# Sixteen planes of x1 read from SBUF instead of from their DRAM copy, and issued before the last copies out; two statistics chunks loaded later

## The chip, the cores and the metric

One core of one Trainium2 chip. The metric is the device time of one launch in microseconds; the kernel before was timed three times.

## What is computed

The input x is (16, 64, 224, 224) in float32. Two layers follow each other, each with a residual:

```
x = x + conv3x3_masked(groupnorm(x))             # 32 groups of 2 channels, no affine part
y = groupnorm(x)
y[:, :16] = conv_31x1(conv_1x31(y[:, :16]))      # depthwise, with biases
x = x + gelu(conv_1x1(y))
```

The second layer needs the group norm statistics of the whole image after the first layer, and its two long depthwise filters touch only the first 16 channels ("planes").

## The kernel before

**Tiling.** An image is cut into its two halves of 112 rows. Partition `64 h + c` holds channel c of half h, so the tile `x1` [128, 112, 224] holds one whole image after layer 0. Work goes by chunks of 4 rows (`BL`), 28 per image (`CH`). The 16 images follow each other.

**Stages.** For image n the program has a short stage `between(n)` and a long one, `phase(n)`. `phase(n)` mixes layer 1 of image n (the 1x1 convolution, L629, its gelu, L459 and L461, the residual sum `add`, L857) chunk by chunk together with layer 0 of image n+1 (normalization L428 and L431, the remainder for the second half-precision operand on GpSimd L397, 3x3 convolution L601, `conv_out` L865 and L868 into `x1`, statistics L876) and with the group norm statistics of image n+2 (`chunk_stats`, L739, of chunks read once more from DRAM).

`between(n)` starts when the last `conv_out` of image n has been written:

- VectorE, with TensorE and GpSimd, turns the statistics into scale and shift: a chain of 15 small steps that ends with the copy to `bc` (L940); GpSimd's part is one power (L390).
- SyncE loads the 16 planes one by one into four slots of the tile `planes` (viewed as `zt`, [112, 4, 2, 224]); a plane has rows on partitions, so it has to be re-laid from its two partitions of `x1`. Before the change it comes from `s_dram`, a DRAM copy of the 16 channels that `save` (L238) has written during the stage ahead: `save` for two chunks at a time, and for the last two chunks alone, at the end of `phase`.
- ScalarE normalizes a plane (`plane_norm`, L502), TensorE filters it vertically (`vertical`, L702 and L704, which counts `va_done`), ScalarE copies it out (`plane_turn`, L508), TensorE filters it horizontally, VectorE adds the bias (`plane_out`, L947), and ScalarE issues its store into `d_dram` (`store_plane`, L512).
- Between them SyncE (half 0) and ScalarE (half 1) issue the loads of statistics chunks 0 to 13 of image n+2 (`load_stats`, L218). Chunks 12 and 13 go into the tile `xs`.

**Hand-over to the next phase.** When all planes are stored, SyncE loads the filtered channels of chunks 0 to 2 from `d_dram` over the same partitions of `x1` (`load_d`, L244), and the first 1x1 convolution can run. After it, `restore` (L253) brings the unfiltered channels of the chunk back from `s_dram` for the residual sum. So `s_dram` is needed in any case.

**What sets the order.** The order on each engine is written out by hand; semaphores connect the engines. DMAs of SyncE go out on one queue (q1), those of ScalarE on another (q10), in the order in which they stand there. Before the change the wait for all saves (`saved`) and the wait for the last statistics of image n+1 (their chunks use the same tile `planes`) stand ahead of the first plane. Planes 4 to 15 each wait for `va_done` of the plane four before, which had their slot.

**Loops.** 13 or 14 of the 16 images run in a hardware loop. `images` puts `between(n); phase(n)` in its body, so an engine jumps back after `phase` and ahead of `between`; `images_turned` puts `phase(n); between(n+1)` there, so the jump lies after `between`. SyncE and GpSimd use `images`, the others `images_turned`.

```
                for c in range(4):
                    load_plane(c)
                for c in range(SPLIT - 4):
                    sp.wait_ge(va_done, n * SPLIT + c + 1)
                    load_plane(c + 4)
                    if stats and c + 4 < PB:
                        load_stats(sp, n + 2, c + 4, (0,))
```

Of the kernel before, what the change touches and what calls it, by code (L numbers as in the profile page):

```python
# [16 lines left out]
def conv_preact_kernel(nc, x, w_co, w_ci, bias0, cmask, imask, k_v, k_h, b_h, b_v, w1t, b1,  # L17
# [5 lines left out]
    NI, C, H, W = x.shape  # L23
    HH = H // 2
    BL = 4
    CH = HH // BL
# [8 lines left out]
    SB, PB = 12, 8  # L35
# [13 lines left out]
    s_dram = nc.dram_tensor("s_x1_split", (SPLIT, H, W), F32, kind="Internal").ap()  # L49
# [3 lines left out]
    with ExitStack() as ctx:  # L53
# [6 lines left out]
        x1 = sb("x1", [P, HH, W])  # L60
# [41 lines left out]
        dt_, zt = work[0:HH], planes[0:HH]  # L102
# [129 lines left out]
        def _(sp):  # L232
# [14 lines left out]
            def restore(n, j):  # L247
# [3 lines left out]
                for h in range(2):  # L251
                    r = HH * h + BL * j
                    sp.dma_start(x1[C * h:C * h + SPLIT, BL * j:BL * j + BL, :], s_dram[:, r:r + BL, :]  # L253
                                 ).then_inc(r_in[j % 4], 16)

            def load_edge(m, h):
                sp.wait_ge(edge_z32[h], m)
                r = HH - h
                sp.dma_start(xe[halves[h], :], x[m][:, r, :]).then_inc(edge_in[h], 16)
# [52 lines left out]
            def phase(n, mix, conv, stats):  # L312
                m = n + 1
                ahead = SB if mix else SA0
                if mix:
                    for j in range(2):
                        restore(n, j)
                        load_d(j + 3)
                for j in range(CH):
                    if mix and j + 2 < CH:  # L320
                        restore(n, j + 2)
                    if mix:
                        store(sp, n, j, 0)
                        if j + 5 < CH:
                            load_d(j + 5)
                    if conv:
                        if j + 6 < CH:
                            load_x(sp, m, j + 6, (0,))
                        elif stats:
                            if j + 6 == CH:  # L330
                                load_edge(m + 1, 1)
                            load_x(sp, m + 1, j + 6 - CH, (0,))
                            if j == CH - 1:
                                load_edge(m + 1, 0)
                    if stats and j + ahead + 2 < CH:
                        load_stats(sp, m + 1, j + ahead + 2, (0,))
                    if conv and j == CH - 1:
                        save(m, j - 1, 1)
                        save(m, j, 1)
                    elif conv and j and j % 2 == 0:  # L340
                        save(m, j - 2, 2)
                    if not mix and j == 1:
                        skew_out()
                    if not mix and j == 3:
                        toe_back()

            def between(n, conv, stats):
                if stats:
                    for k in range(2):
                        load_stats(sp, n + 2, k, (0,))  # L350
                    for u in (0, 1):
                        sp.wait_ge(o_out[u], 1 + 32 * OU * n)
                    for k in range(2, 4):
                        load_stats(sp, n + 2, k, (0,))
                sp.wait_ge(saved, (n + 1) * 16 * (CH + 2))

                if conv:
                    sp.wait_ge(stat_used, (n + 2) * CH + 3)

                def load_plane(c):  # L360
                    sp.dma_start(zt[:, c % 4], s_dram[c:c + 1].rearrange("a (m p) w -> p (a m) w", m=2)
                                 ).then_inc(zt_in[c % 4], 16)

                for c in range(4):
                    load_plane(c)
                for c in range(SPLIT - 4):
                    sp.wait_ge(va_done, n * SPLIT + c + 1)
                    load_plane(c + 4)
                    if stats and c + 4 < PB:
                        load_stats(sp, n + 2, c + 4, (0,))  # L370
                if stats:
                    for k in range(PB, SB):
                        load_stats(sp, n + 2, k, (0,))
                if stats:
                    for k in range(SB, SB + 2):
                        load_stats(sp, n + 2, k, (0,))
                for u in range(4):
                    sp.wait_ge(d_out[u], 1 + (n + 1) * 16 * QS)
                for j in range(3):
                    load_d(j)  # L380
# [6 lines left out]
        def _(pool):  # L387
# [27 lines left out]
            def between(n, conv, stats):  # L415
                power(g2_step, G2_STEPS * n + 7, VE2, R02, g2_pow)

            images(pool, phase, between)

        @block.scalar  # L420
        def _(act):
# [28 lines left out]
            def phase(n, mix, conv, stats):  # L450
# [13 lines left out]

                if mix:
                    gelu(0)
                for j in range(CH):
                    if conv:
                        if j + 3 < CH:
# [19 lines left out]
            def between(n, conv, stats):  # L489
# [8 lines left out]
                act.wait_ge(g2_step, G2_STEPS * (n + 1))  # L498

                def plane_norm(c):  # L500
                    act.wait_ge(zt_in[c % 4], 16 * (QS * n + c // 4 + 1))
                    nc.scalar.activation(zt[:, c % 4], zt[:, c % 4], ACT.Identity, bias=bc[0:HH, c + SPLIT:c + SPLIT + 1],  # L502
                                         scale=bc[0:HH, c:c + 1]).then_inc(znorm, 1)

# [21 lines left out]
                        store_plane(c - 3)  # L526
                for c in range(SPLIT - 3, SPLIT):
                    store_plane(c)
                if stats:
                    for k in range(SB, SB + 2):  # L530
                        load_stats(act, n + 2, k, (1,))

            images_turned(act, phase, between)

# [471 lines left out]
```

## Time and profile before

| | |
|---|---|
| three runs, us | 3966.1, 3975.24, 3985.83 (median 3975.24) |
| the profiled execution | 3987.11 us, its span 3985.3 us |
| TensorE busy | 84% of the span, mean granted clock 0.924 |
| VectorE, ScalarE, GpSimd busy | 72%, 54%, 22% |
| DMA queues q1 (SyncE) and q10 (ScalarE) | 50.5% and 30.8% of the 16 engines' time |

The profile is of one execution. Its stretches repeat with each image; an image in the middle takes about 240 us, of which some 68 us lie between the end of the last `conv_out` and the first matmul of the next mix. All rows that follow a single image are of the same one, whose `between` begins at 979 us. Line numbers are those of the kernel before; the same instruction has another one after the change. Of the letters in the rows, PE is TensorE (PEld its weight loads), DVE VectorE, ACT ScalarE, POOL GpSimd, SP SyncE; SPq and ACTq are DMAs that this engine issues.

### The profile page before, as it was taken

The page shows a single profiled execution, that of the slowest core. Times are in us where ns is not written, and L with a number is a line of the kernel's source. Part 1 is how long each engine was busy: PE and PEld are TensorE (multiplying, and loading weights), DVE is VectorE, ACT ScalarE, POOL GpSimd, SP SyncE. Part 2 cuts the span into 40 slices and gives each one's busy share as a digit, 9 for nine tenths or more (in the row PEclk, how much of TensorE's full clock was granted, in tenths as well). Part 3 has the DMA queues.
Part 4 walks back from the last instruction along what each step waited for, and adds up shares of the span by engine and source line. Part 5 has one row for each costly group of instructions (what it writes and reads, how often), then busy time and mean ns, then how long its engine had stood idle before and what let it go on. Part 6 is the DMA issues. An engine that isn't in the chain of part 4 may idle for free.

```text
span 3985.3 us, 151540 instructions
## 1 busy us (share of the span) xinstructions
PE 3349.7 (84%) x60162; PEld 2482.7 (62%) x60162; DVE 2878.3 (72%) x4489; ACT 2162.6 (54%) x2834; POOL 879.0 (22%) x484
## 2 busy tenths in 40 slices
PE   1898969889797988979889798897979889798995
PEld 1575757656675766657656576566756756566670
DVE  5667959688595976858678586785958678595863
ACT  1335646465564655646555464655646556465655
POOL 0222313122131322313122121221313223131310
PEclk9998989989898998989989899898989989899995
DMA  9958889887887978889887798878879788896767
GB/s 220 222 131 247 232 214 261 218 245 220 223 248 209 260 212 236 230 212 254 214 241 220 200 256 217 237 222 223 249 209 259 206 242 229 210 260 186 207 175 200
DMA packets 422873, 892.69 MB, mean 224 GB/s; under 512 B 89412, under 2 KB 213444, under 8 KB 422084
## 3 DMA queue, kind: packets, MB, share of 16 engines
q1 hardware_dynamic: 256644, 532.41, 50.5%
q10 hardware_dynamic: 165440, 349.67, 30.8%
q8 instruction: 506, 8.29, 0.9%
q14 instruction: 283, 2.32, 0.2%
HBM read 569.77 MB, written 311.95 MB: 221 GB/s over the span
## 4 chain that ended last, share of the span: by engine, by line
PE 44%; DMA 18%; SPq 18%; issue 9%; DVE 7%; ACT 2%; ACTq 2%; DVEq 0%; POOL 0%; POOLq 0%
PE ps L601 31%; PE ps L629 6%; DMA x<-s_x_split 5%; SPq L253 4%; DMA gt<-in_x 4%; DMA planes<-s_x_split 4%; SPq L244 3%; PE ps L702 3%; PE ps L704 3%; DMA s_dw_out<-work 3%; SPq L238 3%; SPq L229 2%; DMA x<-s_dw_out 2%; SPq L224 2%; SPq L218 2%
## 5 line engine op out<-in xcount | busy, mean ns | idle before, releaser
L601 PE MATMUL ps<-zh,wt 64*64 64x448 f16 (+1 forms) x34560 | 1847.1, 341 | 59.5 <-DVE x L868 40.5
L601 PEld LDWEIGHTS ps<-zh,wt 64*64 64x64 f16 x34560 | 1223.1, 108 | 582.8 <-issue 277.7
L397 POOL TENSOR_TENSOR zl<-z,zh 128x896 f16<-128x896 f32 x448 | 861.9, 1924 | 2793.0 <-ACT z L431 2778.7
L601 PE MATMUL ps<-zl,wt 64*64 64x448 f16 (+1 forms) x17280 | 1082.5, 339 | 8.7 <-issue 8.7
L601 PEld LDWEIGHTS ps<-zl,wt 64*64 64x64 f16 x17280 | 645.4, 108 | 182.0 <-issue 14.1
L428 ACT ACTIVATE zh<-xt,v 128x896 f16<-128x896 f32 x448 | 509.3, 1137 | 453.7 <-PE ps L601 185.7
L629 PE MATMUL ps<-x,w1n 64*64 64x448 f32 x3584 | 487.4, 610 | 287.1 <-DMA x<-s_dw_out 186.4
L868 DVE SCALAR_TENSOR_TENSOR x<-ps,v,xt 64x448 f32<-64x448 f32 x896 | 611.5, 683 | 13.3
L857 DVE SCALAR_TENSOR_TENSOR gt<-gt,v,x 128x896 f32<-128x896 f32 x224 | 329.0, 1469 | 295.3 <-DMA x<-s_x_split 293.8
L876 DVE BATCH_NORM_STATS2 st<-x 128x6 f32<-128x448 f32 x896 | 516.5, 618 | 15.5
L431 ACT ACTIVATE z<-xt,v 128x896 f32<-128x896 f32 x448 | 501.6, 1120 | 0.0
L857 DVE SCALAR_TENSOR_TENSOR work<-work,v,x 128x896 f32<-128x896 f32 x224 | 343.0, 1531 | 130.7 <-DMA x<-s_x_split 119.0
L502 ACT ACTIVATE planes<-planes,bc 112x448 f32<-112x448 f32 x256 | 192.0, 758 | 432.7 <-DMA planes<-s_x_split 420.9
L629 PEld LDWEIGHTS ps<-x,w1n 64*64 64x64 f32 x3584 | 149.6, 144 | 401.3 <-issue 308.6
L459 ACT ACTIVATE gt<-ps,v 128x448 f32<-128x448 f32 x224 | 141.2, 630 | 471.4 <-PE ps L629 337.4
L947 DVE TENSOR_TENSOR work<-ps,dbias 112x448 f32<-112x448 f32 x256 | 157.9, 621 | 304.3 <-PE ps L704 241.5
L865 DVE SCALAR_TENSOR_TENSOR x<-ps,v,xt 128x448 f32<-128x448 f32 x448 | 300.8, 672 | 63.7 <-PE ps L601 35.0
L739 DVE BATCH_NORM_STATS2 st<-xs 128x6 f32<-128x448 f32 (+1 forms) x448 | 254.3, 614 | 110.6 <-DMA xs<-in_x 110.0
L702 PE MATMUL ps<-toe,planes 112*112 112x127 f32 x1024 | 221.8, 302 | 129.4 <-ACT planes L502 101.8
L459 ACT ACTIVATE work<-ps,v 128x448 f32<-128x448 f32 x224 | 141.5, 632 | 265.5 <-issue 134.5
L461 ACT ACTIVATE work<-ps,v 64x448 f32<-64x448 f32 x448 | 281.7, 629 | 5.6
L461 ACT ACTIVATE gt<-ps,v 64x448 f32<-64x448 f32 x448 | 281.7, 629 | 5.6
(96 smaller groups left out, 2054.8 us busy)
## 6 DMA issues: line engine op xcount, KB each, us to landing
xt<-in_x SPq DMA_DIRECT2D x454, 224.0 KB, 4.4
xt<-in_x ACTq DMA_DIRECT2D x442, 224.0 KB, 4.2
xs<-in_x SPq DMA_DIRECT2D x244, 224.0 KB, 4.8
planes<-s_x_split SPq DMA_DIRECT2D x256, 196.0 KB, 4.7
s_dw_out<-work ACTq DMA_DIRECT2D x256, 196.0 KB, 3.8
x<-s_dw_out SPq DMA_DIRECT2D x896, 56.0 KB, 3.2
x<-s_x_split SPq DMA_DIRECT2D x896, 56.0 KB, 3.8
out_y<-gt ACTq DMA_DIRECT2D x224, 224.0 KB, 4.7
```

The costliest lines, as they stand in the source:

```text
L397: nc.gpsimd.tensor_tensor(zl[:, ring(c), 1:W + 1], z32[:, c % 2], zh[:, ring(c), 1:W + 1], ALU.subtract).then_inc(zl_done, 1)
L428: nc.scalar.activation(zh[:, ring(c), 1:W + 1], xt[:, c % XS], ACT.Identity, bias=col(NB1), scale=col(R1)).then_inc(zh_done, 1)
L431: nc.scalar.activation(z32[:, c % 2], xt[:, c % XS], ACT.Identity, bias=col(NB1), scale=col(R1)).then_inc(z32_done, 1)
L459: nc.scalar.activation(flat(g[:, 0:2]), ps[:, b, 0:N], ACT.Gelu, bias=col(BU), scale=1.0)
L461: ins = nc.scalar.activation(flat(g[halves[h], 2:4]), ps[halves[1 - h], b + 1, 0:N], ACT.Gelu, bias=v[halves[h], BU:BU + 1], scale=1.0)
L601: ins = nc.tensor.matmul(ps[tile_of(h, g), conv_bank(c) + g, e * W:(e + nr) * W], wt[halves[h], hl, 3 * ky + kx, :], zz[halves[h], row:row ...
L629: ins = nc.tensor.matmul(ps[tile_of(h, g), mix_bank(n, j) + g, 0:N], w1n[halves[h], :], x1[halves[h], r:r + 2, :], start=True, stop=True)
L702: nc.tensor.matmul(o[:, m * H:m * H + BAND], planes[0][:, m * HH:(m + 1) * HH], band[:, PAD:TW], start=(m == 0), stop=False, skip_group_ch ...
L857: dve_.scalar_tensor_tensor(result(j), result(j), col(B0), x1[:, BL * j:BL * j + BL, :], ALU.add, ALU.add).then_inc(sum_done, 1)
L865: dve_.scalar_tensor_tensor(flat(x1[:, r:r + 2, :]), ps[:, b, 0:N], col(SOUT), flat(xt[:, j % XS, 0:2, :]), ALU.mult, ALU.add)
L868: ins = dve_.scalar_tensor_tensor(flat(x1[half, r + 2:r + 4, :]), ps[halves[1 - h], b + 1, 0:N], v[half, SOUT:SOUT + 1], flat(xt[half, j % ...
L876: ins = dve_.bn_stats(st2[:, 2 * j + r, :], x1[:, BL * j + 2 * r:BL * j + 2 * r + 2, :])
```

## The change

`load_plane` now reads `x1` itself: two DMAs for a plane, one for each half, each from one partition of `x1` (100352 bytes in a row) to 112 partitions of `zt`. Its semaphore so counts 32 for a plane. Planes 0 to 3 are issued at the end of `phase`, in its last step (j = 27), ahead of the last two `save`s and of that step's `store` and `load_x`; the two saves come next. The wait for all saves moves to the end of `between`, ahead of `load_d`, which overwrites the channels in `x1`. Statistics chunks 12 and 13 are loaded in `phase`: on SyncE each behind one of the first two `restore`/`load_d` pairs, on ScalarE behind the first gelu. GpSimd changes from `images` to `images_turned`. TensorE and VectorE keep their instructions.

```diff
--- before.py
+++ after.py
@@ -253,6 +253,10 @@
                     sp.dma_start(x1[C * h:C * h + SPLIT, BL * j:BL * j + BL, :], s_dram[:, r:r + BL, :]
                                  ).then_inc(r_in[j % 4], 16)
 
+            def load_plane(m, c):
+                for h in range(2):
+                    sp.dma_start(zt[:, c % 4, h], x1[C * h + c:C * h + c + 1, :, :]).then_inc(zt_in[c % 4], 16)
+
             def load_edge(m, h):
                 sp.wait_ge(edge_z32[h], m)
                 r = HH - h
@@ -316,9 +320,19 @@
                     for j in range(2):
                         restore(n, j)
                         load_d(j + 3)
+                        if stats:
+                            load_stats(sp, m + 1, ahead + j, (0,))
                 for j in range(CH):
                     if mix and j + 2 < CH:
                         restore(n, j + 2)
+                    if conv and j == CH - 1:
+                        if stats:
+                            sp.wait_ge(stat_used, (m + 2) * CH + 3)
+                        sp.wait_ge(evac_done, (m + 1) * CH + EV0)
+                        for c in range(4):
+                            load_plane(m, c)
+                        save(m, j - 1, 1)
+                        save(m, j, 1)
                     if mix:
                         store(sp, n, j, 0)
                         if j + 5 < CH:
@@ -334,10 +348,7 @@
                                 load_edge(m + 1, 0)
                     if stats and j + ahead + 2 < CH:
                         load_stats(sp, m + 1, j + ahead + 2, (0,))
-                    if conv and j == CH - 1:
-                        save(m, j - 1, 1)
-                        save(m, j, 1)
-                    elif conv and j and j % 2 == 0:
+                    if conv and j and j % 2 == 0:
                         save(m, j - 2, 2)
                     if not mix and j == 1:
                         skew_out()
@@ -352,28 +363,15 @@
                         sp.wait_ge(o_out[u], 1 + 32 * OU * n)
                     for k in range(2, 4):
                         load_stats(sp, n + 2, k, (0,))
-                sp.wait_ge(saved, (n + 1) * 16 * (CH + 2))
-
-                if conv:
-                    sp.wait_ge(stat_used, (n + 2) * CH + 3)
-
-                def load_plane(c):
-                    sp.dma_start(zt[:, c % 4], s_dram[c:c + 1].rearrange("a (m p) w -> p (a m) w", m=2)
-                                 ).then_inc(zt_in[c % 4], 16)
-
-                for c in range(4):
-                    load_plane(c)
                 for c in range(SPLIT - 4):
                     sp.wait_ge(va_done, n * SPLIT + c + 1)
-                    load_plane(c + 4)
+                    load_plane(n, c + 4)
                     if stats and c + 4 < PB:
                         load_stats(sp, n + 2, c + 4, (0,))
                 if stats:
                     for k in range(PB, SB):
                         load_stats(sp, n + 2, k, (0,))
-                if stats:
-                    for k in range(SB, SB + 2):
-                        load_stats(sp, n + 2, k, (0,))
+                sp.wait_ge(saved, (n + 1) * 16 * (CH + 2))
                 for u in range(4):
                     sp.wait_ge(d_out[u], 1 + (n + 1) * 16 * QS)
                 for j in range(3):
@@ -415,7 +413,7 @@
             def between(n, conv, stats):
                 power(g2_step, G2_STEPS * n + 7, VE2, R02, g2_pow)
 
-            images(pool, phase, between)
+            images_turned(pool, phase, between)
 
         @block.scalar
         def _(act):
@@ -464,6 +462,9 @@
 
                 if mix:
                     gelu(0)
+                    if stats:
+                        for k in range(SB, SB + 2):
+                            load_stats(act, m + 1, k, (1,))
                 for j in range(CH):
                     if conv:
                         if j + 3 < CH:
@@ -498,7 +499,7 @@
                 act.wait_ge(g2_step, G2_STEPS * (n + 1))
 
                 def plane_norm(c):
-                    act.wait_ge(zt_in[c % 4], 16 * (QS * n + c // 4 + 1))
+                    act.wait_ge(zt_in[c % 4], 32 * (QS * n + c // 4 + 1))
                     nc.scalar.activation(zt[:, c % 4], zt[:, c % 4], ACT.Identity, bias=bc[0:HH, c + SPLIT:c + SPLIT + 1],
                                          scale=bc[0:HH, c:c + 1]).then_inc(znorm, 1)
 
@@ -526,9 +527,6 @@
                         store_plane(c - 3)
                 for c in range(SPLIT - 3, SPLIT):
                     store_plane(c)
-                if stats:
-                    for k in range(SB, SB + 2):
-                        load_stats(act, n + 2, k, (1,))
 
             images_turned(act, phase, between)
```

SyncE at the end of the first `phase`, which mixes nothing, as it stands before (`x` is x1, `xs` and `gt` are statistics chunks, `xt` and `xe` inputs of the convolution, L159 is the jump into the loop; in the later phases a store of `out_y` stands here too, behind the first of these rows):

```order
L238 DMA s_x_split<-x 16x1792 x2
L224 DMA xt<-in_x 64x896
L259 DMA xe<-in_x 64x224
L238 DMA s_x_split<-x 16x896 x4
L159 UNCONDITIONAL_BRANCH
L159 ISA
```

SyncE a little further on, at the first planes of `between`, as it stands before (L355 waits for the saves):

```order
L218 DMA gt<-in_x 64x896
L218 ISA
L218 DMA gt<-in_x 64x896
L355 ISA
L361 DMA planes<-s_x_split 112x2x224 x4
L367 ISA
L361 DMA planes<-s_x_split 112x2x224
```

and the end of the first `phase` after the change:

```order
L238 DMA s_x_split<-x 16x1792 x2
L258 DMA planes<-x 112x1x224 x8
L238 DMA s_x_split<-x 16x896 x4
L224 DMA xt<-in_x 64x896
L263 DMA xe<-in_x 64x224
L159 UNCONDITIONAL_BRANCH
L159 ISA
```

The eight transfers of planes 0 to 3 have moved ahead of the last four saves and of the jump; plane 4 stays where it was, behind the jump and four statistics chunks.

SyncE from the last statistics chunks of `between` into `phase`, before:

```order
L218 DMA xs<-in_x 64x896
L213 REGISTER_ALU
L218 ISA
L218 DMA xs<-in_x 64x896
L378 ISA
L244 DMA x<-s_dw_out 16x896 x6
L248 ISA
L253 DMA x<-s_x_split 16x896 x2
L244 DMA x<-s_dw_out 16x896 x2
L248 REGISTER_ALU
```

and after:

```order
L374 ISA
L376 ISA
L244 DMA x<-s_dw_out 16x896 x6
L248 ISA
L253 DMA x<-s_x_split 16x896 x2
L244 DMA x<-s_dw_out 16x896 x2
L213 REGISTER_ALU
L218 ISA
L218 DMA xs<-in_x 64x896
L248 REGISTER_ALU
```

The loads of chunks 12 and 13 into `xs` no longer stand ahead of the six `load_d` transfers; each follows a `restore` and its `load_d`. L374 is the wait for the saves, in its new place.

## Rows read from the trace of the kernel before

**Rows 1.** The page: span.

```profile
span 3985.3 us, 151540 instructions
```

**Rows 2.** Waits of the engines: who, for whom, us in total, times, longest.

```profile
ACT planes L502 <- DMA planes<-s_x_split: 420.9, 167, 20.0
...
DVE gt L857 <- DMA x<-s_x_split: 293.8, 121, 11.3
...
PE ps L629 <- DMA x<-s_dw_out: 186.4, 39, 11.0
```

**Rows 3.** Stretches: engine busy us (count), TensorE clock, DMA share, GB/s.

```profile
979.00:988.00 9.00, 8.23 (x154) 6.58 (x152) 5.45 (x23) 0.00 (x0) 0.55 (x1) 1.00 0.78 240
988.00:996.40 8.40, 1.23 (x26) 0.80 (x18) 3.92 (x8) 0.00 (x0) 0.00 (x0) 0.84 0.76 168
996.40:1028.40 32.00, 25.92 (x200) 25.15 (x201) 11.38 (x21) 17.55 (x28) 0.00 (x0) 0.88 0.83 202
1028.40:1047.20 18.80, 6.57 (x60) 6.22 (x58) 7.39 (x14) 2.39 (x4) 0.00 (x0) 0.76 0.87 240
```

**Rows 4.** SyncE queue in time: start, us, line, transfer, count.

```profile
978.37 1.26 SPq L229 DMA_DIRECT2D out_y<-work  x1
...
981.20 2.06 SPq L238 DMA_DIRECT2D s_x_split<-x  x4
988.93 1.20 SPq L218 DMA_DIRECT2D xs<-in_x  x2
...
991.78 7.89 SPq L361 DMA_DIRECT2D planes<-s_x_split  x5
...
1000.93 0.50 SPq L361 DMA_DIRECT2D planes<-s_x_split  x1
```

**Rows 5.** The other engines, in time, around the same hand-over.

```profile
977.34 1.38 DVE L868 SCALAR_TENSOR_TENSOR x<-ps,v,xt 64x448 f32<-64x448 f32 x2
...
983.61 0.55 POOL L390 TENSOR_TENSOR v<-v 128x1 f32<-128x1 f32 x1 [5.47 <-DVE v L928]
...
987.61 0.18 DVE L940 COPY bc<-ps 128x32 f32<-128x32 f32 x1
...
996.42 2.13 ACT L502 ACTIVATE planes<-planes,bc 112x448 f32<-112x448 f32 x3 [19.84 <-DMA planes<-s_x_split]
```

**Rows 6.** ScalarE: normalization of plane 4 and of the last plane.

```profile
1002.46 0.76 ACT L502 ACTIVATE planes<-planes,bc 112x448 f32<-112x448 f32 x1 [1.00 <-DMA planes<-s_x_split]
...
1028.41 0.76 ACT L502 ACTIVATE planes<-planes,bc 112x448 f32<-112x448 f32 x1 [0.90 <-DMA planes<-s_x_split]
```

**Rows 7.** The end of the stretch: SyncE, then ScalarE, TensorE and VectorE.

```profile
1039.25 1.52 SPq L218 DMA_DIRECT2D xs<-in_x  x2
1041.05 3.87 SPq L244 DMA_DIRECT2D x<-s_dw_out  x6
...
1033.85 4.52 ACTq L512 DMA_DIRECT2D s_dw_out<-work  x4
...
1049.21 0.63 ACT L459 ACTIVATE gt<-ps,v 128x448 f32<-128x448 f32 x1 [15.55 <-PE ps L629]
...
1047.20 1.77 PE L629 MATMUL ps<-x,w1n 64*64 64x448 f32 x8 [10.37 <-DMA x<-s_dw_out]
...
1057.29 1.15 DVE L739 BATCH_NORM_STATS2 st<-xs 128x6 f32<-128x448 f32 x2
```

**Rows 8.** Transfers of the whole run: count, KB each, median us to landing.

```profile
planes<-s_x_split SPq DMA_DIRECT2D x256, 196.0 KB, 4.7
...
x<-s_dw_out SPq DMA_DIRECT2D x896, 56.0 KB, 3.2
...
s_taps<-pa SPq DMA_DIRECT2D x1, 3584.0 KB, 27.8
```

**Rows 9.** DMA rate: 965 to 1000 us in 40 slices; one stretch with SyncE alone.

```profile
GB/s 49 131 274 270 243 397 229 320 162 49 131 188 193 356 371 352 361 377 299 324 320 259 260 215 49 9 0 9 33 246 258 209 205 190 205 292 290 40 0 0
...
40.00:60.00 20.00, 0.00 (x0) 0.00 (x0) 14.39 (x27) 0.00 (x0) 0.00 (x0) 1.00 1.04 247
```

## The prediction

> **What bounds the kernel now.** I read the span [rows 1], then the waits: ScalarE stands 420.9 us in all for planes, TensorE 186.4 us for the filtered channels that `load_d` brings, VectorE 293.8 us for restored channels [rows 2]. The first two lie in `between`, so I cut one image there. TensorE works 164.96 us of 172.80 after the hand-over: there it is the bound. From 988 to 996.4 us it works 1.23 us of 8.40, and in the last 18.8 us ahead of the mix 6.57 [rows 3]. So per image 8.4 us pass with nearly nothing done, then come 32 us in which TensorE works 25.9 and the DMA engines are 83% busy, then 18.8 us of draining.
>
> What fills the 8.4 us stands in SyncE's queue [rows 4]. The last `conv_out` ends at 977.34 + 1.38 = 978.72 [rows 5]. SyncE issues a store, two loads and the saves until 983.26, then nothing until 988.93 (its jump to the loop's start, 5.7 us), four statistics loads, and only at 991.78 the first plane. Scale and shift are ready at 987.61 + 0.18 = 987.8, the first normalization starts at 996.42 [rows 5]. The planes are late, not the statistics.
>
> **The change, part by part.**
>
> *Planes 0 to 3.* SyncE waits for the last `conv_out` (978.72; it is there at about 978.4, so 0.3 us) and issues eight transfers. I take 0.4 us each, from the four saves' 2.06 us [rows 4] rounded down for the shorter source: 3.3 us, to 982.0. A plane from DRAM takes 4.7 us to land [rows 8]. At that price plane 0 lands at 984.3 and plane 3 at 986.9, all ahead of 987.8. Scale and shift then set the start: 988.0 instead of 996.4, **8.4 us earlier for planes 0 to 3**.
>
> *What is pushed back.* Saves, store and two loads follow: 2.1 and 2.7 us, to 986.9. Who needs them? The saves are waited for only ahead of `load_d`, 50 us on; the loads feed the convolution after the mix starts; the store frees a slot for `plane_out`, which needs it at about 992. All at nothing.
>
> *Plane 4 on.* These stay behind the jump: 986.9 + 5.7 = 992.6, plus the four statistics pairs (988.93 to 991.78, 2.85 us) = 995.4. Before, the fifth plane transfer ended at 991.78 + 7.89 = 999.67 with 0.3 us for its issue, so at 999.4 [rows 4]. **4.0 us earlier.** Plane 5, at 1000.93 before [rows 4], follows with the same lead, as va_done is no longer what it waits for. The later planes are fed through DMA engines that are 83% busy, with the same bytes as before, less the 0.8 MB of planes 0 to 3 that now pass while the engines are partly idle (76% from 988 to 996.4 [rows 3]). I count 4.0 us for the stage, not 8.4: the lead of plane 4 is the one that reaches the end. Ends of this term: 1 us (byte pace) and 8.4 us (the whole early start).
>
> *Chunks 12 and 13.* Today their loads go out at 1039.25, `load_d` at 1041.05, and the mix starts at 1047.20 [rows 7]: 6.15 us for a transfer with a median of 3.2 [rows 8]. SyncE's `load_d` waits for the last plane store, which ScalarE issues until 1033.85 + 4.52 = 1038.37 [rows 7], so it will not be issued earlier; but 0.9 MB no longer stand in front of it. I take 5.3 us to landing down to 3.2: **2.1 us**, in the 14 images that have statistics; at least 0 and at most 6.15 - 3.2 = 3.0. Given back: the same 0.9 MB come in the first steps of the mix, where VectorE waits for restores [rows 2] and wants chunk 12 at 1057.29 [rows 7]. ScalarE issues its halves behind a gelu that now starts at 1049.21 [rows 7] plus 1.9 us of work; with 5 us to land, they come at about 1056, just in time. 0.9 MB at 238 GB/s [rows 3] are 3.9 us of DMA, of which 16% of idle engines take some: I take 1.0 us, ends 0 and 3.9.
>
> *GpSimd's jump.* It lay ahead of L390, whose engine had waited 5.47 us for VectorE anyway [rows 5]; now it lies behind it. Nothing, and a reserve.
>
> *Price of a read from one partition.* Each half of a plane now comes from one partition, 98 KB, by 16 engines at once. The trace has no such read. Near end: no dearer than from DRAM, 4.7 us to land [rows 8]. A bulk read of SBUF, `s_taps<-pa`, brought 3584 KB out of 32 partitions in 27.8 us beside other loads [rows 8], 4 GB/s for each partition, which bounds nothing. Far end: a partition serves one engine's worth. All 16 reached 397 GB/s [rows 9], so 24.8 GB/s for one: 100352 B take 4.05 us, a plane 4.05 if its halves come side by side, 8.1 one after the other. The point at which it decides: the last plane is normalized at 1028.41 [rows 6], the first is issued at 978.8, some 1.8 us are latency, so 16 planes have 47.8 us: **3.0 us a plane** is break-even. I take the near end, since planes queue four deep and both halves' partitions can work at once, but the far end is close above the break-even point and stays a rival of nearly equal weight.
>
> The Trainium skill (*SBUF — State Buffer*, "Door 1: The DMA port swizzle") speaks against this change: DMA rate goes by how many of 16 ports the partitions reach, four partitions in a row share a port, and it lists 27.6 GB/s measured for partitions 0 to 3. By that estimate a half is 3.7 us, 16 planes 59 us side by side or 118 us in turn, both over the break-even point. On the trace: SyncE alone, loading halves in turn, moved 247 GB/s with all engines busy, against 397 with both queues [rows 9], which is what such a rule does to halves of 64 partitions; for reads no row decides.
>
> **Sum.** 16 x 4.0 = 64; 14 x (2.1 - 1.0) = 15; together 79 us. The profiled execution took 3987.1 us, 12 over the median of 3975.2: 3908 against the former, **3896** against the latter.
>
> **Rivals.**
>
> 1. *One partition cannot feed 16 engines (slower).* The place is every plane load; it decides from 3.0 us a plane. At 4.05 us a plane the last arrives at 978.8 + 1.8 + 16 x 4.05 = 1045.4, 17.0 us late, less 1.1 for the chunks: 16 us x 16 = 256 us, 4231. In turn, 8.1 us: 82 us late per image, 5260. For it: the arithmetic above and the in-turn rate in [rows 9]. Against: nothing measured here for reads. Chance 0.38, of it 0.10 for over 4300. The page's rule is this rival, and gives 27 us late for each image, 4390, or more.
> 2. *The stage goes by its own pace (no change).* TensorE is at 25.92 us of 32 and the DMA engines at 83% there [rows 3]; if bytes or TensorE pace it, the early start only shifts waits, and chunks 12 and 13 collide with the restores for 3.9 us. 16 x 1 + 14 x (2.1 - 3.9) = -9: 3966 to 3984. Chance 0.12.
> 3. *The whole start comes through.* If planes from SBUF also relieve DRAM of 256 reads of 196 KB [rows 8], the stage keeps all 8.4 us: 16 x 8.4 + 14 x 2.1 = 164, 3811. That is my forecast's own upper end, chance within it.
> 4. *The change doesn't do what it says.* If `va_done` still gates plane 4 because normalization starts only when more planes land, the lead is lost; then it is rival 2.
>
> **How the numbers follow.** My case 0.50, rival 2 0.12, rival 1 0.38. In my case the time lies between 3811 and 3945. The range must reach into rival 1: 3815 to 4300 leaves out about 0.10 above and 0.05 below. About 0.5% (20 us) is what a measurement of this kernel can tell from no change: faster 0.51, same 0.11, slower 0.38.
>
> **What would show it.** Right: plane transfers issued at 979, landing in under 5 us and under 3 us apart; first L502 at 988; ScalarE's wait for planes far below 420.9 us; `load_d` landing in about 3 us; the mix some 6 us earlier. Wrong: plane transfers that take over 7 us to land, TensorE and ScalarE with gaps ahead of each plane, stores and statistics loads slower beside them; or a first start at 988 and a mix that starts as late as before; or VectorE waiting for `xs` in the first steps of the mix.

## The result

The change made the kernel **slower by 14.0%**: 4533.8 us (4 runs, 4514.8 to 4543.1) beside 3971.8, ratio 1.1399 with the 95% interval 1.1362 to 1.1435. 3896 was predicted; the range (3815 to 4300) missed too. It is rival 1, and dearer than rival 1 was priced.

### The profile after

The waits of the engines (who, for whom, us in total, times, longest), to be read beside [rows 2]:

```profile
ACT planes L503 <- DMA planes<-x: 732.9, 240, 8.0
DVE work L945 <- DMA s_dw_out<-work: 550.9, 164, 9.4
PE ps L700 <- ACT pa L509: 495.0, 197, 11.4
...
ACT planes L503 <- DVE bc L938: 181.5, 16, 12.1
...
PE ps L627 <- DMA x<-s_dw_out: 148.6, 39, 8.6
```

ScalarE's wait for planes grew from 420.9 to 732.9 us, though its first wait is now for scale and shift (L938): 181.5 us over 16 images, 11.3 each. Planes 0 to 3 are early, as planned, and all the others late. TensorE's wait for `load_d` fell from 186.4 to 148.6 us. The waits of VectorE for stores (L945) and of TensorE for `pa` (L700) lie in the same stage; VectorE waited 62.7 us for these stores before.

SyncE's queue in the hand-over of the same image, whose `between` now begins at 1091.5 us (start, us, line, transfer, count), for [rows 4, 7]:

```profile
1091.63 12.71 SPq L258 DMA_DIRECT2D planes<-x  x8
1104.46 4.83 SPq L238 DMA_DIRECT2D s_x_split<-x  x4
1109.55 0.56 SPq L229 DMA_DIRECT2D out_y<-work  x1
...
1115.05 1.17 SPq L218 DMA_DIRECT2D xs<-in_x  x2
1116.55 1.14 SPq L218 DMA_DIRECT2D gt<-in_x  x2
1118.15 1.21 SPq L258 DMA_DIRECT2D planes<-x  x2
...
1134.59 35.75 SPq L258 DMA_DIRECT2D planes<-x  x16
...
1187.73 3.27 SPq L244 DMA_DIRECT2D x<-s_dw_out  x6
```

VectorE, ScalarE and TensorE in it, for [rows 5 to 7]:

```profile
1090.17 1.38 DVE L866 SCALAR_TENSOR_TENSOR x<-ps,v,xt 64x448 f32<-64x448 f32 x2
...
1100.63 0.18 DVE L938 COPY bc<-ps 128x32 f32<-128x32 f32 x1
...
1100.85 0.76 ACT L503 ACTIVATE planes<-planes,bc 112x448 f32<-112x448 f32 x1 [11.48 <-DVE bc L938]
...
1109.86 0.76 ACT L503 ACTIVATE planes<-planes,bc 112x448 f32<-112x448 f32 x1 [2.46 <-DMA planes<-x]
...
1125.04 0.76 ACT L503 ACTIVATE planes<-planes,bc 112x448 f32<-112x448 f32 x1 [3.93 <-DMA planes<-x]
...
1175.20 0.76 ACT L503 ACTIVATE planes<-planes,bc 112x448 f32<-112x448 f32 x1 [2.90 <-DMA planes<-x]
...
1190.89 1.77 PE L627 MATMUL ps<-x,w1n 64*64 64x448 f32 x8 [7.63 <-DMA x<-s_dw_out]
```

The last `conv_out` ends at 1091.55. The eight transfers of planes 0 to 3 hold SyncE for 12.71 us, 1.6 each, where 0.4 were assumed. All behind them slips with them: the saves go at 1104.46, plane 4 at 1118.15, which is 26.6 us after the last `conv_out` (before 20.7). Scale and shift are there at 1100.81, plane 0 is normalized at 1100.85, plane 3 at 1109.86, and then nothing comes for 15 us. The last eight planes take 35.75 us, 4.5 each. The last normalization is 83.7 us after the last `conv_out`, against 49.7 before [rows 5, 6]; the mix starts 99.3 after it, against 68.5 [rows 5, 7].

The stretch from there to the first normalization, the planes, and the drain (columns as in [rows 3]):

```profile
1091.50:1100.70 9.20, 8.44 (x156) 6.28 (x154) 5.64 (x24) 0.00 (x0) 0.55 (x1) 1.00 0.93 196
1100.70:1175.90 75.20, 42.84 (x258) 39.43 (x248) 16.21 (x30) 18.12 (x29) 0.00 (x0) 0.70 0.76 115
1175.90:1191.50 15.60, 6.22 (x36) 5.57 (x40) 6.72 (x12) 1.69 (x4) 0.00 (x0) 0.68 0.74 205
```

The 32 us of [rows 3] have become 75.2, in which the DMA engines are busy 76% of the time and move 115 GB/s instead of 202. They are not idle, they stand in transfers that hardly advance. TensorE's mean granted clock is 0.70 there instead of 0.88, a mixture of its two levels (1.00 and 0.50 in the rows), and its busy time over the run went from 3349.7 to 3611.6 us. That is no cause of the loss: it works 43 of the 75 us and stands for the rest.

In the middle images (1 to 13 of 0 to 15, means over the trace, times in us from the end of the last `conv_out` to the start of what is named; the same reading was made of every kernel below):

```
                 plane 0  plane 4  plane 15  load_d   mix    image    last image,
                 normal.  normal.  normal.   issued   starts  period   us a plane
before             17.4     23.5     48.2     60.9     66.7    241.0    1.68
the change          9.3     33.3     84.5     97.1    100.4    273.4    4.26
1 chunks alone     17.8     23.8     49.8     62.3     65.4    239.0    1.60
2 planes alone      9.2     33.5     84.4     97.1    103.0    277.0    4.27
3 spread source     9.3     22.0     45.1     57.9     61.1    234.9    1.65
4 half planes       9.3     31.6     73.5     86.0     89.0    263.1    3.72
5 rotated           9.3     31.0     79.1     91.9     95.2    268.1    3.75
6 early copy       10.3     21.2     46.8     59.3     62.5    236.1    1.65
7 neighbour        10.8     50.3    132.1    144.3    147.6    320.6    7.55
8 two queues       17.2     40.6     97.1    109.4    112.2    286.7    4.61
9 four further      9.2     33.2     86.7     99.1    102.4    275.8    4.51
10 plus 32         10.6     50.1    132.0    144.4    147.7    321.2    7.70
11 same partition  10.6     50.3    131.8    144.3    147.6    321.0    7.53
12 source alone    20.0     33.9     83.9     96.7    102.6    275.5    3.89
```

The last column is the time from the normalization of plane 0 to that of plane 15 in the last image, which has no statistics loads beside it, over 15. The period went up by 32.4 us an image and the start of the mix by 33.7: the whole loss is made ahead of the mix.

### The profile page after: what moved, and what is told of

Its sections match the earlier page's. It is cut to its first block, busy times and chain, and to the rows that moved or that the text cites. A ratio compares the mean times of both kernels' runs of the same rounds, so it can differ in the third digit from the quotient of the medians.

```text
span 4529.3 us, 151739 instructions
## 1 busy us (share of the span) xinstructions
PE 3611.6 (80%) x60162; PEld 2704.0 (60%) x60162; DVE 2882.4 (64%) x4489; ACT 2161.6 (48%) x2834; POOL 874.4 (19%) x484
## 4 chain that ended last, share of the span: by engine, by line
PE 39%; SPq 23%; DMA 20%; issue 7%; DVE 6%; ACT 2%; ACTq 2%; DVEq 0%
PE ps L599 29%; SPq L258 9%; DMA planes<-x 8%; PE ps L627 5%; DMA x<-s_x_split 4%; DMA s_dw_out<-work 3%; SPq L244 3%; SPq L253 3%; SPq L238 3%; DMA gt<-in_x 2%; PE ps L700 2%; DVE x L866 2%; SPq L229 2%; PE ps L702 2%; SPq L224 2%
## 5 line engine op out<-in xcount | busy, mean ns | idle before, releaser
L700 PE MATMUL ps<-toe,planes 112*112 112x127 f32 x1024 | 295.1, 382 | 506.5 <-ACT pa L509 495.0
L627 PE MATMUL ps<-x,w1n 64*64 64x448 f32 x3584 | 486.2, 605 | 242.4 <-DMA x<-s_dw_out 148.6
L503 ACT ACTIVATE planes<-planes,bc 112x448 f32<-112x448 f32 x256 | 194.5, 760 | 914.4 <-DMA planes<-x 732.9
L945 DVE TENSOR_TENSOR work<-ps,dbias 112x448 f32<-112x448 f32 x256 | 158.8, 621 | 640.3 <-DMA s_dw_out<-work 550.9
L700 PEld LDWEIGHTS ps<-toe,planes 112*112 112x112 f32 x1024 | 205.5, 247 | 566.7 <-ACT pa L509 459.2
L700 PE MATMUL ps<-toe,pa 112*112 112x127 f32 x1024 | 281.2, 371 | 6.7 <-DVE work L945 6.6
```

What stands on the lines that cost most here:

```text
L627: ins = nc.tensor.matmul(ps[tile_of(h, g), mix_bank(n, j) + g, 0:N], w1n[halves[h], :], x1[halves[h], r:r + 2, :], start=True, stop=True)
L700: nc.tensor.matmul(o[:, m * H:m * H + BAND], planes[0][:, m * HH:(m + 1) * HH], band[:, PAD:TW], start=(m == 0), stop=False, skip_group_ch ...
```

## The experiments

Rival 1 as a theory: the price is that of 16 engines reading one partition (S). Against it: the order of SyncE's work and the number of transfers (Q), the statistics chunks (C).

### 1 and 2: the parts apart

`chunks_alone` is the kernel before with only the statistics part:

```diff
@@ phase, SyncE: for j in range(2) @@
                         restore(n, j)
                         load_d(j + 3)
+                        if stats:
+                            load_stats(sp, m + 1, ahead + j, (0,))
...
-                if stats:
-                    for k in range(SB, SB + 2):
-                        load_stats(sp, n + 2, k, (0,))
```

and the same on ScalarE, as in the change. `planes_alone` is the change with just these lines taken back.

> The kernel before with the two statistics chunks alone moved behind the first restores; planes still from the DRAM copy, nothing else changed. Theory S (the source: planes are slow because one partition feeds 16 engines): the chunks part is independent and worth 14 x (2.1 to 2.6) us, the shortening of load_d to mix in the two profiles (5.8 to 3.3 us per image), so about 30 us faster than before, 3940. Theory C (the chunks now collide with the restores and cost as much as they give): 3965 to 3985, no change.

> The change without its statistics part: planes from x1, chunks 12 and 13 loaded where they were. Theory S: the whole loss lies here, so 4534 + 30 = about 4565, ratio near 1.148. Theory C or any story in which the two parts hurt together: well under 4534.

Measured: the chunks alone 3956.5 us beside 3987.6, **0.9917 (0.9892 to 0.9943)**; the planes alone 4571.6, **1.1462 (1.1431 to 1.1494)**. The loss lies in the planes, and the statistics part is a gain in either setting. From `load_d` to the mix it is now 3.1 us instead of 5.8 (table: 65.4 - 62.3). But `load_d` itself goes out 1.4 us later than before (62.3 for 60.9), so the mix starts only 1.3 us sooner; the period is 2.0 us shorter, so nothing is given back after the start of the mix. Why `load_d` is later the runs do not show. C falls.

### 3: the same transfers from many partitions

```diff
                 for h in range(2):
-                    sp.dma_start(zt[:, c % 4, h], x1[C * h + c:C * h + c + 1, :, :]).then_inc(zt_in[c % 4], 16)
+                    sp.dma_start(zt[:, c % 4, h], x1[0:HH, 2 * c + h, :]).then_inc(zt_in[c % 4], 16)
```

> The changed kernel with one edit: each half of a plane is read from 112 partitions of x1 (one row of 896 bytes of each, so the wrong data) instead of from one partition; destination, sizes, number of transfers, order and waits are the same. Theory S: plane transfers land in under 5 us instead of 7.3 and are issued in about 0.5 us each instead of 1.6; the time falls to the 3896 that was forecast or a little above, 3880 to 3940. Theory Q (the price is that of 512 transfers from SBUF to SBUF of 98 KB each, or of the order on SyncE, whatever they read): 4500 to 4550, as the change.

The planes then hold other rows of x1, so this kernel leaves the right result out; only what its transfers cost counts. Measured: 3915.6 us beside 3987.6, **0.9825 (0.9798 to 0.9853)**. With the same number of transfers, bytes, pieces of 896 bytes, order and waits the loss turns into the gain that was forecast. Q falls, S stands. Its plane transfers, and below them those of the change (count, KB each, median us to landing):

```profile
planes<-x SPq DMA_DIRECT2D x512, 98.0 KB, 4.2
```

```profile
planes<-x SPq DMA_DIRECT2D x512, 98.0 KB, 7.3
```

and ScalarE's two waits for a plane's start, for scale and shift and for planes:

```profile
ACT planes L503 <- DVE bc L938: 183.4, 16, 12.2
...
ACT planes L503 <- DMA planes<-x: 162.0, 137, 3.2
```

### 4: one half alone

```diff
-                for h in range(2):
-                    sp.dma_start(zt[:, c % 4, h], x1[C * h + c:C * h + c + 1, :, :]).then_inc(zt_in[c % 4], 16)
+                sp.dma_start(zt[:, c % 4, 0], x1[c:c + 1, :, :]).then_inc(zt_in[c % 4], 16)
```

> The changed kernel without the transfer of half 1 of each plane (its rows keep what the slot held; one transfer of 98 KB per plane, the semaphore counts 16). It tells whether the halves go side by side or in turn. In the change 16 planes take 75 us after the first (norm of plane 0 to norm of plane 15), 4.5 to 5 us a plane. Theory T (in turn: each partition alone gives its 98 KB in 2.25 us, 45 GB/s, and the second waits): half the bytes take half the time, 2.3 to 2.5 us a plane, under the 3.0 of break-even, and the kernel comes to 3900 to 3950. Theory B (both at once, each at 22 GB/s): a half alone still takes 4.5 us, and the kernel stays at 4450 to 4530.

(The semaphore counts 16 for a plane again.) Measured: 4367.2 us in one run, between the two forecasts. With half the bytes a plane takes 3.72 us instead of 4.26. So T (in turn) falls, and of B (both at once) the half that counts is right: the halves already went nearly side by side. The rate is not B's 22 GB/s: 100352 bytes in 3.72 us are **27.0 GB/s out of one partition**, for all 16 engines together. With both halves it is 47 GB/s out of two.

The rate can be read without the pace of the stage. In the last image, from 4.0 to 10.5 us after the last `conv_out`, no transfer but those of planes 0 to 3 is under way. The change, half planes, rotated (run 5), neighbour (run 7) and four further (run 9) in it (columns as in [rows 3], the last two the DMA share and GB/s):

```profile
4355.80:4362.30 6.50, 2.15 (x11) 1.92 (x12) 2.60 (x18) 0.76 (x1) 0.55 (x1) 0.50 0.78 57
```

```profile
4196.90:4203.40 6.50, 2.21 (x11) 1.98 (x12) 2.54 (x17) 1.41 (x2) 0.55 (x1) 0.50 0.78 27
```

```profile
4268.00:4274.50 6.50, 2.16 (x11) 1.93 (x12) 2.59 (x18) 1.26 (x2) 0.55 (x1) 0.50 0.73 73
```

```profile
5064.10:5070.60 6.50, 1.59 (x9) 1.36 (x9) 2.52 (x17) 0.76 (x1) 0.55 (x1) 0.50 0.77 27
```

```profile
4390.00:4396.50 6.50, 2.19 (x11) 1.96 (x12) 2.56 (x17) 0.76 (x1) 0.55 (x1) 0.50 0.79 58
```

The 16 engines are 78% busy in the first two and move 57 GB/s out of two partitions at a time, 27 out of one.

### 7, 9, 10 and 11: who shares the 27 GB/s

All four are the change with half 1 read from elsewhere, so its rows are not those of the plane:

```diff
-    x1[C * h + c:C * h + c + 1, :, :]
+    x1[c ^ h:(c ^ h) + 1, :, :]               # 7: the neighbour
+    x1[c ^ (4 * h):(c ^ (4 * h)) + 1, :, :]   # 9: four further
+    x1[32 * h + c:32 * h + c + 1, :, :]       # 10: 32 further
+    x1[c:c + 1, :, :]                         # 11: the same partition
```

> The change with half 1 of plane c read from the neighbouring partition (c with its last bit turned, wrong data) instead of from partition 64 + c, all else the same. Theory N (neighbours share 27 GB/s): the two halves now compete, 7.4 us a plane instead of 4.3 in the last image, some 40 us more for each image, 5050 to 5250. Theory O (each partition has its own 27 GB/s): 4500 to 4560, as the change.

> Control for the neighbouring-partition run (5292): half 1 of plane c is read from a partition four further or four back (c with bit 2 turned, wrong data). If the 27 GB/s belong to groups of four neighbours, the halves no longer compete: about 4.3 us a plane in the last image, 4500 to 4560, as the change. If a wider group (16 partitions) shares it: 7.5 us a plane and 5250 to 5300.

> Half 1 of plane c is read from partition c + 32 (wrong data). By the Trainium skill's table (SBUF — State Buffer, Door 1) partitions 0 to 3 and 32 to 35 are on one port. If reads go by that table: as the neighbouring-partition run, 7.5 us a plane in the last image, 5250 to 5300. If the group is one of neighbours only: 4500 to 4560.

> Both halves of plane c are read from partition c (wrong data). If a partition has no limit of its own below that of its group: exactly as two neighbours, 7.5 us a plane in the last image, 5270 to 5320. If one partition serves two rows at once worse than two partitions do: above 5350.

Measured: 5291.9, 4571.2, 5300.7 and 5300.0 us, each one run; the beside runs of the kernel before took 3974.6 for the first and 3997.0 for the others, so 4571 is the time of the change, to 0.5% (1.1437 against 1.1399 times the kernel before). Plane transfers of runs 7, 9 and 10:

```profile
planes<-x SPq DMA_DIRECT2D x512, 98.0 KB, 11.9
```

```profile
planes<-x SPq DMA_DIRECT2D x512, 98.0 KB, 7.5
```

```profile
planes<-x SPq DMA_DIRECT2D x512, 98.0 KB, 12.0
```

A neighbour, the partition 32 further and the same partition once more all give 7.5 to 7.7 us a plane, 200704 bytes at 26.6 GB/s for the 7.55 of run 7; the row above has 27 GB/s. Four further gives nearly what 64 further gave (4.51 us a plane and 58 GB/s, beside 4.26 and 57). A partition has no limit of its own below the group's, and the group is not one of neighbours alone: partition c + 32 is in it and c + 4 isn't. Of the neighbours only the next one (0 with 1, 2 with 3) was tried.

The Trainium skill (*SBUF — State Buffer*, "Door 1: The DMA port swizzle") says that four neighbours and the four that lie 32 further share one of 16 ports, at 27.2 GB/s each. Runs 4, 7, 9, 10 and 11 agree, with 27.0 and 26.6 GB/s, as far as they go, and they are reads of SBUF.

### 5 and 8: can the order or a second queue help?

`rotated` takes the planes as 0, 4, 8, 12, 1, 5, ..., with the channel of the i-th plane `p(i) = 4 * (i % 4) + i // 4` in every place that names it; `two_queues` lets ScalarE issue half 1:

```diff
+                def load_half(c):
+                    act.dma_start(zt[:, c % 4, 1], x1[C + c:C + c + 1, :, :]).then_inc(zt_in[c % 4], 16)
...
                     plane_turn(c)
+                    if c + 4 < SPLIT:
+                        load_half(c + 4)
```

> The change with the 16 planes taken in another order, 0, 4, 8, 12, 1, 5, ... (every place that names a plane's channel follows), so that the four planes in flight never lie in neighbouring partitions. The first runs: a half plane from one partition takes 3.7 us (half_planes, last image: 64.9 - 9.0 = 55.9 us for 15), 27 GB/s, and both halves together 4.27. Theory N (the limit belongs to a group of neighbouring partitions that share a way out, so planes 0 to 3 compete with each other): now up to four planes come at once; under 3 us a plane, and the kernel at 3900 to 4050. Theory O (the limit is of each partition, but the engines take their transfers in the order of the queue, all 16 on the same one): order of the planes is of no use, 4500 to 4540.

> The change with half 1 of every plane issued by ScalarE on its queue. If queue order keeps the halves partly in turn (4.65 us a plane in the middle images, 3.8 for one half alone), they now go fully side by side: 3.8 us a plane, norm of plane 15 some 10 us sooner, 4370 to 4420, near the kernel with half the planes' bytes (4367). If both already share something other than the queue: 4500 to 4560. Plane stores on ScalarE's queue may now wait behind plane loads, which would show as a longer way from the last norm to the last store (9.5 us in the change).

Measured: rotated 4439.3 us beside 3974.6, **1.1180 (1.1144 to 1.1217)**; two queues 4729.0 in one run. Rotated gains a little on the change and is far from N: 3.75 us a plane in the last image, 4439 us where N said 3900 to 4050 and O 4500 to 4540. The row of run 5 above shows more than two partitions at work at once: 73 GB/s, where two gave 57. But if the eight halves of the four planes in flight lay in eight groups, these could give 216 (an estimate, 8 x 27). That the engines take their pieces in the order of the queue and so mostly stand at the same few partitions, as O has it, fits these numbers; no run here shows it alone.

Two queues missed both forecasts: 4.61 us a plane and the last plane 12.6 us later than in the change. Its transfers:

```profile
planes<-x SPq DMA_DIRECT2D x256, 98.0 KB, 8.3
planes<-x ACTq DMA_DIRECT2D x256, 98.0 KB, 8.6
```

The first normalization comes at 17.2 us instead of 9.3, since ScalarE now issues four blocked transfers ahead of it. What makes a plane dearer in the last image, 4.61 us instead of 4.26, stands in its trace. First a stretch in which both halves are in flight and one around plane 4 (columns as in [rows 3]), then ScalarE around the latter:

```profile
4544.80:4549.20 4.40, 1.31 (x8) 1.16 (x8) 2.31 (x16) 0.00 (x0) 0.55 (x1) 0.50 0.85 59
4566.80:4570.80 4.00, 0.00 (x0) 0.00 (x0) 0.04 (x1) 0.07 (x1) 0.00 (x0) 0.68 0.79 27
```

```profile
4559.68 0.52 ACTq L499 DMA_DIRECT2D planes<-x  x1
...
4570.73 0.76 ACT L510 ACTIVATE planes<-planes,bc 112x448 f32<-112x448 f32 x1 [9.94 <-DMA planes<-x]
4570.81 0.52 ACTq L499 DMA_DIRECT2D planes<-x  x1
```

With both halves in flight two queues move what one queue did, 59 GB/s. But ScalarE's program has `load_half(6)` behind the normalization of plane 4, which waits for that plane; so half 1 of plane 6 goes out at 4570.81, 6.6 us behind its half 0 (4564.22 on SyncE's queue), and meanwhile one half runs alone at 27 GB/s. The loss is one of the order on ScalarE, not of the second queue; a run with another order was not made.

### 12: the source alone

The kernel before with `load_plane` of the change in its old place, behind the saves, the jump and four statistics loads:

```diff
-                    sp.dma_start(zt[:, c % 4], s_dram[c:c + 1].rearrange("a (m p) w -> p (a m) w", m=2)
-                                 ).then_inc(zt_in[c % 4], 16)
+                    for h in range(2):
+                        sp.dma_start(zt[:, c % 4, h], x1[C * h + c:C * h + c + 1, :, :]).then_inc(zt_in[c % 4], 16)
```

> The kernel before with nothing changed but the source of the planes: x1 instead of the copy, still behind the saves, the jump and the four statistics loads. Theory S alone (the price is that of the reads): the first plane is issued 12.8 us after the last conv_out, 16 planes at 4.6 to 5.0 us take 75 us and the last is normalized at 89 to 92, some 6 us later than in the change (84.5): ratio to before 1.16 to 1.18, and the early issue would have been worth 6 us an image. Theory H (the early issue itself costs: SyncE is held 12.7 us by eight blocked transfers, the saves and plane 4 come late, and the port lies idle in between): the last plane is normalized no later than in the change, 80 to 85, ratio 1.13 to 1.15.

(The semaphore counts 32 for a plane, as in the change.) Measured: 4557.6 us beside 3997.0, **1.1406 (1.1377 to 1.1436)**. Planes alone, with the early issue, is at 1.1462 (1.1431 to 1.1494), and the two intervals touch: the early issue was worth nothing. The first plane is issued 12.7 us later here, but plane 4 is normalized at 33.9 instead of 33.5 and the last at 83.9 instead of 84.4. In the change plane 4 lies behind a SyncE that eight blocked transfers hold, and no plane transfer is in flight meanwhile: plane 3 is normalized at 1109.86, so it has landed, and plane 4 goes out at 1118.15. H (the early issue itself costs) holds.

### 6: a version that beats both

Planes from the DRAM copy, 0 to 3 ahead of the jump behind the last saves; chunks and GpSimd's jump as in the change.

```diff
@@ phase, SyncE, in the step j == CH - 1 @@
                     if mix and j + 2 < CH:
                         restore(n, j + 2)
+                    if conv and j == CH - 1:
+                        save(m, j - 1, 1)
+                        save(m, j, 1)
...
                     if conv and j == CH - 1:
-                        save(m, j - 1, 1)
-                        save(m, j, 1)
+                        if stats:
+                            sp.wait_ge(stat_used, (m + 2) * CH + 3)
+                        sp.wait_ge(saved, (m + 1) * 16 * (CH + 2))
+                        for c in range(4):
+                            load_plane(c)
```

> Planes from the DRAM copy as before, but planes 0 to 3 issued at the end of the phase, ahead of SyncE's jump, behind the last two saves and the wait for them; chunks 12 and 13 moved as in the change, and GpSimd's jump too. It keeps what the change wanted and leaves out the read from one partition. The wrong-data kernel with spread sources gave 3916 beside 3988. Theory S: saves land at about 5 us after the last conv_out, planes 0 to 3 at 10 to 12, so the first normalization is some 1 to 2 us later than there: 3910 to 3935, ratio 0.980 to 0.987. Against it: if waiting for the saves ahead of the jump costs SyncE more than it gains, 3957 as with the chunks alone, or above.

Measured: 3922.8 us beside 3974.6, **0.9863 (0.9833 to 0.9893)**: 1.4% faster than the kernel before, with an interval clear of no change, and 13.5% faster than the change. Of the 1.4% the chunks alone give 0.8 (run 1); the early planes add the rest, though the two intervals still touch. Its SyncE queue: saves, the four planes in 1.82 us, and plane 4:

```profile
971.13 4.92 SPq L238 DMA_DIRECT2D s_x_split<-x  x6
...
981.17 1.82 SPq L257 DMA_DIRECT2D planes<-s_x_split  x4
...
989.44 0.49 SPq L257 DMA_DIRECT2D planes<-s_x_split  x1
```

and its wait for planes, 420.9 us before:

```profile
ACT planes L503 <- DMA planes<-s_x_split: 314.7, 175, 13.2
```

The first normalization comes at 10.3 us, the last at 46.8 (before 17.4 and 48.2).

## Why the prediction was wrong

- **The step that failed** is "I take the near end" in the price of a read from one partition. 4.7 us to landing, as from DRAM, was taken; measured are 7.3 us for a half (the median), 4.26 us a plane in the last image, 4.65 in the middle ones ((84.5 - 33.3) / 11). The near end was also no pace at all: transfers that queue overlap, so their time to landing says little of how fast planes follow each other. In run 4 half the bytes have a median of 9.7 us to landing and a pace of 3.72; from DRAM it was 4.7 and 1.68. The break-even pace of 3.0 us is not contradicted: run 3 with 1.65 gains, every kernel with 3.7 or more loses, and none lies between.
- **The reason given for it** was that planes queue four deep and both halves' partitions work at once. The second is true (57 GB/s for two, 27 for one) and still leaves 3.7 us a plane, which the far end said (4.05, side by side). The first helps little: neighbours share one rate (run 7), and with the planes in flight four partitions apart (run 5) a plane still takes 3.75 us.
- **Rival 1 was the mechanism; its size was off.** It gave 4231 us. It put the last plane at 1045.4, 66.7 us after the last `conv_out`; it came at 84.5. Of the 17.8 us, 11.2 lie ahead of plane 4 (33.3 instead of 0.1 + 1.8 + 5 x 4.05 = 22.1) and 6.6 in the 11 planes after it (0.6 each). 16 x 17.8 = 285, which with 4231 is 4516, beside 4534 measured. The prediction's other price for it, 27 us late and 4390 by the rule that it cites from the Trainium skill (*SBUF — State Buffer*, "Door 1: The DMA port swizzle"), does not follow from its own 59 or 118 us: in its sum these estimates are 11.2 us late and 4137, or 70.2 us late and 5081.
- **0.4 us for an issue** failed with it: 1.6 us, where run 3, with only the source changed, has 0.7. So "all at nothing" for what is pushed back failed: plane 4 was issued 6 us later, not 4.0 earlier; in run 3 it is 3.2 us earlier (mean of the middle images).
- **Right, where the source does not interfere** (run 3): the first start at 9.3 us, as predicted; the last plane 3.1 us sooner for 4.0. The lead of planes 0 to 3, 8.1 us, did not come through, as argued. That 72 us in all came for 79 is partly luck: the chunks gave about twice their 15 us (run 1), which leaves some 39 for the planes where 64 were forecast.
- **The jumps**: SyncE's gap at its jump was put at 5.7 us (5.3 is the mean of the middle images before) and GpSimd's move at nothing. The gap is 3.4 to 3.7 us in the change and in runs 2, 3 and 6, which move GpSimd's jump, and 5.2 to 5.3 in runs 1 and 12, which don't. SyncE also jumps later in the former, so which of the two does it is not shown.
- **The chunks**: 2.1 us an image were expected and 1.0 of it given back. The first was about right (2.7 from `load_d` to the mix in run 1), nothing was given back in the mix, and it measures 0.8% (0.6 to 1.1), about 33 us for 15 predicted.
- **The odds**: nothing in the trace showed a read from one partition, and the far end was worked out from rows, the near end only borrowed. The bound with an argument should have had the greater weight, the more so as the rule that the prediction cites from the Trainium skill (*SBUF — State Buffer*, "Door 1: The DMA port swizzle") said the same. What the prediction adds for it from [rows 9], 247 GB/s with the halves in turn, is weak: the change shows two such transfers of one queue running side by side.

## What to carry to other kernels

Look at how many partitions a transfer touches on each side, not only at its bytes and pieces: a re-layout out of one partition ran at 27 GB/s for all sixteen engines, and the detour through DRAM that existed anyway was over twice as fast (1.68 us a plane for 4.26). A time to landing is a latency; ask for the pace. A transfer that hardly advances also holds the engine that issues behind it (1.6 us each for 0.7), so issuing it early can make all later work late. Put a control with the same transfers and a spread source beside such a change first; it tells the price of the source in one run.

## What the runs showed of the hardware that was not expected

- One partition gave 16 DMA engines 27.0 GB/s together (3.72 us for 100352 bytes, run 4); two halves from a partition and its neighbour, c and c + 32, or c twice shared that (7.5 to 7.7 us for 200704 bytes, runs 7, 10, 11), from partitions four or 64 apart they did not (4.3 to 4.5 us, run 9 and the change).
- Planes 0, 4, 8 and 12 in flight together reached 73 GB/s (run 5), where planes 0 to 3 gave 57 (the change).
- Issue of such a transfer on SyncE took 1.6 us (8 in 12.71), where the same eight from many partitions (run 3) took 5.44 us, 0.7 each; it held saves, stores and loads of other data back.
- A second queue for the second half moved no more bytes while both halves were in flight (59 GB/s for 57) and made the kernel slower (4729 us for 4534, run 8), as ScalarE issued its halves behind waits.
